# Edge sums as float32 products, one more picked group, and a later first load of edge features

### Which function is being tuned?

```python
h = jnp.maximum(_layernorm(x, axis=-1), 0.0)
x = x + _L0_gnn_ref(h, edge_index, ...)       # three layers with mean aggregation
h = jnp.maximum(_layernorm(x, axis=-1), 0.0)

def _mlp(x, W1, b1, W2, b2):
    return jax.nn.gelu(x @ W1 + b1, approximate=False) @ W2 + b2

# in the second network, x is h
messages = _mlp(x[src] + edge_attr, We1, be1, We2, be2)
aggregated = jax.ops.segment_sum(messages, dst, num_segments=x.shape[0])
return _mlp((1.0 + eps) * x + aggregated, Wu1, bu1, Wu2, bu2)
```

### What was edited?

The messages of a group are written once, in float32, and the edge sum is one float32 product for each tile and piece of the window, in place of two float32r products. VectorE's subtraction and ScalarE's second Gelu are gone, and the sum waits for ScalarE alone. Windows no longer begin and end at even nodes. Fifteen groups are picked in place of fourteen. The first load of edge features is issued behind the last store of the table, no longer ahead of it. The store of a finished chunk of nodes is issued a turn later (8 in place of 7).

```diff
--- before.py
+++ after.py
@@ -54,12 +54,10 @@
         self.FG = -(-(self.FT - 1) // self.FTG) + 1
         self.SLOPE = P * self.FTG * n_nodes / n_edges
         self.LAST = (self.FT - 1) * P * n_nodes / n_edges
-        self.ends = [e + e % 2 for e in self.node_end]
-        self.window = [(max(0, int(min(g * self.SLOPE, self.LAST)) - self.MARGIN - 1) // 2 * 2,
-                        min(self.ends[-1], int((g + 1) * self.SLOPE) + self.MARGIN + 4) // 2 * 2)
-                       for g in range(self.FG)]
+        self.window = [(max(0, int(min(g * self.SLOPE, self.LAST)) - self.MARGIN - 1),
+                        min(n_nodes, int((g + 1) * self.SLOPE) + self.MARGIN + 3)) for g in range(self.FG)]
         self.W = max(hi - lo for lo, hi in self.window)
-        self.SHARES = 14
+        self.SHARES = 15
         reach = self.FG - 2 * self.FTG
         self.picked = [self.FTG - 1 + i * (reach - self.FTG + 1) // (self.SHARES - 1) for i in range(self.SHARES)]
         self.node_group = [max(g for g in range(self.FG) if self.window[g][0] < e) for e in self.node_end]
@@ -100,8 +98,8 @@
 
     def pieces(self, g):
         lo, hi = self.window[g]
-        return [(c, max(lo, self.cols(c)[0]), min(hi, self.ends[c])) for c in range(self.NC)
-                if max(lo, self.cols(c)[0]) < min(hi, self.ends[c])]
+        return [(c, max(lo, self.cols(c)[0]), min(hi, self.node_end[c])) for c in range(self.NC)
+                if max(lo, self.cols(c)[0]) < min(hi, self.node_end[c])]
 
     def blocks(self, c):
         return range(c * self.NBC, min(self.NB, (c + 1) * self.NBC))
@@ -248,7 +246,7 @@
     AHEAD, OH_AHEAD = 2, 2
     SELECT = 8
     CENTRE = NP * NB // 2
-    TAKE, MIX, SUM, UP, ACTIVE, DOWN, ADD, STORE = 2, 3, 4, 4, 4, 5, 6, 7
+    TAKE, MIX, SUM, UP, ACTIVE, DOWN, ADD, STORE = 2, 3, 4, 4, 4, 5, 6, 8
     END = G + STORE + 1
     FLAG, KEEP = 12, 13
     with ExitStack() as ctx:
@@ -296,10 +294,8 @@
         work = sb("work", [P, 2, CHUNK])
         c25 = sb("c25", [P, N], U8)
         flag, worst = sb("flag", [P, 4]), sb("worst", [P, 8])
-        WIDTH = -(-(N + s.DW) // 4) * 4
-        by_node = slab("counts_slab", NB * WIDTH)
-        flat = k["counts_slab"][:, 0:NB * WIDTH]
-        adj = flat.rearrange("p (b n) -> p b n", n=WIDTH)
+        adj = sb("adj", [P, NB, -(-(N + s.DW) // 4) * 4], U8)
+        flat = adj[:, :, :].rearrange("p b n -> p (b n)")
         by_slot = slab("region", 14336)
         region = k["region"][:, :]
         wide = placed_at("wide", [P, WIDE, CHUNK], F32R, by_slot)
@@ -321,10 +317,8 @@
 
         rows, o = carve(flat, 0, (RW, T * D), F32)
         pre, o = carve(flat, o, (PR, T * D), F32)
-        message = placed_at("message", [P, MS, 2, T * D], F32R, by_node + o)
-        o += MS * 2 * T * D * 4
-        onehot = placed_at("onehot", [P, OH, T, W], F32R, by_node + o)
-        o += -(-OH * T * W * 4 // 32) * 32
+        msg, o = carve(flat, o, (MS, T * D), F32)
+        onehot, o = carve(flat, o, (OH, T, W), F32)
         aT, o = carve(flat, o, (2, CHUNK), F32)
         order, o = carve(flat, o, (2, NT), I32)
         order_gt, o = carve(flat, o, (NT,), F32)
@@ -375,8 +369,7 @@
         src_in = [sem(f"src_in{i}") for i in range(2)]
         ea_in = [sem(f"ea_in{i}") for i in range(EA)]
         gathered = [sem(f"gathered{i}") for i in range(RW)]
-        z_ready, pre_ready = sem("z_ready"), sem("pre_ready")
-        rounded, msg_ready = sem("rounded"), sem("msg_ready")
+        z_ready, pre_ready, msg_ready = sem("z_ready"), sem("pre_ready"), sem("msg_ready")
         oh_ready, agg_done, taken = sem("oh_ready"), sem("agg_done"), sem("taken")
         node_mixed, node_summed, up_mixed, up_active, down_mixed, node_added, stored = (
             sem("node_mixed"), sem("node_summed"), sem("up_mixed"), sem("up_active"), sem("down_mixed"),
@@ -560,13 +553,11 @@
             sp.dma_start(group_ends[:, :, :].rearrange("a b g -> a (b g)"), t["group_ends"]).then_inc(tile_in, 16)
             for c in range(NC):
                 b = s.blocks(c)
-                if c == NC - 1:
-                    sp.wait_ge(dense_done, LAYERS * NC)
-                    load_edges(0)
                 sp.wait_ge(rows_kept, c + 1)
                 sp.dma_start(table[b[0] * NP:(b[-1] + 1) * NP, :].rearrange("(b p) d -> p b d", p=NP),
                              grows[0:NP, c % 2, 0:len(b) * D].rearrange("p (b d) -> p b d", d=D)
                              ).then_inc(rows_out[c % 2], 16)
+            load_edges(0)
             for i in range(2):
                 sp.dma_start(src_rows[:, i, :], src_columns(i)).then_inc(src_in[i], 16)
             sp.dma_start(dst_tile[:, :], t["dst_tiles"]).then_inc(dst_tile_in, 16)
@@ -898,13 +889,6 @@
                     in1=dst_abs[:, s.tile(g):s.tile(g) + n].rearrange("p (n a) -> p n a", a=1).to_broadcast(shape),
                     op0=ALU.add, op1=ALU.is_equal).then_inc(oh_ready, 1)
 
-            def message_rest(g):
-                w = s.tiles(g) * D
-                whole = z_group(g) if g in s.picked else pre[:, s.by_rows(g) % PR, 0:w]
-                dve.wait_ge(rounded, g + 1)
-                dve.tensor_tensor(message[:, g % MS, 1, 0:w], whole, message[:, g % MS, 0, 0:w].bitcast(F32),
-                                  ALU.subtract).then_inc(msg_ready, 1)
-
             def source_offsets(i):
                 if i == 0:
                     dve.wait_ge(placed, 2)
@@ -1031,9 +1015,6 @@
                             dve.wait_ge(msg_ready, s.of_ordinal(r - PR) + 1)
                         dve.tensor_tensor(pre[:, r % PR, 0:w], z_group(g), rows[:, r % RW, 0:w],
                                           ALU.add).then_inc(pre_ready, 1)
-                if 1 <= g <= G:
-                    message_rest(g - 1)
-                if g < G:
                     for i, b in s.selections(g + 1):
                         select_sources(i, b)
                 if g == 0:
@@ -1184,12 +1165,11 @@
                         act.wait_ge(agg_done, g - MS + 1)
                     if g in s.picked:
                         act.wait_ge(flipped, s.picked.index(g) + 1)
-                        act.copy(message[:, g % MS, 0, 0:w], z_group(g)).then_inc(rounded, 1)
+                        act.copy(msg[:, g % MS, 0:w], z_group(g)).then_inc(msg_ready, 1)
                     else:
-                        summands = pre[:, s.by_rows(g) % PR, 0:w]
                         act.wait_ge(pre_ready, s.by_rows(g) + 1)
-                        act.activation(message[:, g % MS, 0, 0:w], summands, ACT.Gelu)
-                        act.activation(summands, summands, ACT.Gelu).then_inc(rounded, 1)
+                        act.activation(msg[:, g % MS, 0:w], pre[:, s.by_rows(g) % PR, 0:w], ACT.Gelu
+                                       ).then_inc(msg_ready, 1)
 
         @block.tensor
         def _(pe):
@@ -1430,12 +1410,9 @@
                     if opens and c >= AG:
                         pe.wait_ge(taken, c - AG + 1)
                     for j in range(s.tiles(g)):
-                        for p in range(2):
-                            ins = pe.matmul(agg_ps(c, lo, hi), message[:, g % MS, p, j * D:(j + 1) * D],
-                                            onehot[:, g % OH, j, at_lo:at_lo + hi - lo],
-                                            start=opens and j == 0 and p == 0,
-                                            stop=g == s.node_group[c] and j == s.tiles(g) - 1 and p == 1,
-                                            skip_group_check=True)
+                        ins = pe.matmul(agg_ps(c, lo, hi), msg[:, g % MS, j * D:(j + 1) * D],
+                                        onehot[:, g % OH, j, at_lo:at_lo + hi - lo], start=opens and j == 0,
+                                        stop=g == s.node_group[c] and j == s.tiles(g) - 1, skip_group_check=True)
                 ins.then_inc(agg_done, 1)
 
             for g in range(AHEAD):
```

### What did one profiled run look like?

How to read it: one execution, slowest core, us unless ns; L and a number is a source line. 1 busy time by engine, 2 the same in 40 slices (tenths; PEclk the granted TensorE clock), 3 DMA queues, 4 the chain that set the end, 5 groups by cost and what they waited for, 6 DMA issues and landing times.

```text
span 1049.2 us, 14817 instructions
## 1 busy us (share of the span) xinstructions
PE 880.5 (84%) x4846; PEld 678.3 (65%) x4846; DVE 625.6 (60%) x1886; ACT 372.1 (35%) x665; POOL 429.0 (41%) x455
## 2 busy tenths in 40 slices
PE   4888999999999999645949896897797985887876
PEld 2544555558788777544838675676676865776775
DVE  8799999954544555445826565375465654654622
ACT  3666777735555554111302221122222221212221
POOL 1000000001222323476867666666656765665720
PEclk9889999999999999876958997896898886888956
DMA  3200101100000000562323333232323323232310
GB/s 126 60 2 13 12 12 12 13 10 1 1 1 2 20 11 20 117 170 63 109 73 113 94 115 103 83 118 81 108 74 113 113 75 111 83 104 79 104 42 15
DMA packets 37374, 67.52 MB, mean 64 GB/s; under 512 B 14673, under 2 KB 24876, under 8 KB 37164
## 3 DMA queue, kind: packets, MB, share of 16 engines
q1 hardware_dynamic: 25772, 42.89, 13.7%
q0 software_dynamic: 11520, 23.62, 8.8%
HBM read 63.18 MB, written 3.30 MB: 63 GB/s over the span
## 4 chain that ended last, share of the span: by engine, by line
PE 68%; issue 11%; DVE 10%; another core or an unknown queue 5%; ACT 2%; DMA 2%; POOL 0%; ACTq 0%; SPq 0%; DVEq 0%
PE f_ps L1390 14%; PE f_ps L1335 13%; PE f_ps L1434 10%; PE f_ps L1328 8%; PE f_ps L1376 8%; PE f_ps L1212 3%; PE f_ps L1205 2%; PE f_ps L1302 2%; DVE f_select L924 1%; PE f_ps L1264 1%; DVE f_counts_slab L1032 1%; DVE f_region L701 1%; DVE f_message L905 1%; DVE f_region L699 1%
## 5 line engine op out<-in xcount | busy, mean ns | idle before, releaser
L649 POOL DMA_INDIRECT f_counts_slab<-table,f_by_edge x360 | 377.0, 1047 | 203.7 <-issue 105.5
L1390 PE MATMUL f_ps<-f_select,f_pair 125*128 125x512 f32 x700 | 210.2, 449 | 15.4 <-issue 7.9
L924 DVE TENSOR_SCALAR f_select<-f_offset 128x512 fp32r<-128x512 f16 x350 | 134.8, 437 | 118.2 <-PE f_ps L1390 69.9
L634 POOL CAST f_wide<-f_counts_slab 125x500 fp32r<-125x500 uint8 (+1 forms) x70 | 40.6, 580 | 361.7 <-ACT f_counts_slab L1067 216.0
L1434 PE MATMUL f_ps<-f_onehot,f_message 128*128 128x96 f32 (+18 forms) x984 | 148.1, 293 | 46.2 <-issue 36.5
L1434 PEld LDWEIGHTS f_ps<-f_onehot,f_message 128*128 128x128 f32 x984 | 146.9, 219 | 57.3 <-issue 45.4
L1390 PEld LDWEIGHTS f_ps<-f_select,f_pair 125*128 125x128 f32 x700 | 143.7, 213 | 59.6 <-issue 20.1
L1335 PE MATMUL f_ps<-f_wide,f_pair 125*128 125x500 f32 (+1 forms) x700 | 162.5, 385 | 1.6 <-DVE f_wide L758 0.6
L1191 ACT ACTIVATE f_message<-f_counts_slab 128x512 fp32r<-128x512 f32 (+1 forms) x91 | 57.0, 626 | 272.3 <-DVE f_counts_slab L1032 202.2
L1376 PE MATMUL f_ps<-f_We,f_region 128*128 128x128 f32 x720 | 128.4, 325 | 23.1 <-issue 17.7
L1067 ACT CAST f_counts_slab<-f_ps 128x500 f32 x213 | 126.1, 592 | 55.6 <-PE f_ps L1212 41.4
(11 more groups left out here) (149 smaller groups left out, 814.0 us busy)
## 6 DMA issues: line engine op xcount, KB each, us to landing
f_region<-in_edge_attr_T SPq DMA_DIRECT2D x34, 768.0 KB
f_counts_slab<-table,f_by_edge POOLq DMA_INDIRECT x360
f_src_rows<-in_src_row SPq DMA_DIRECT2D x14, 256.0 KB
f_counts_slab<-inv SPq DMA_DIRECT2D x1, 1562.5 KB
table<-f_region SPq DMA_DIRECT2D x6, 250.0 KB
out<-f_xT SPq DMA_DIRECT2D x6, 250.0 KB
f_rcntT<-inv SPq DMA_DIRECT2D x5, 250.0 KB, 4.5
f_xT<-in_xT SPq DMA_DIRECT2D x1, 812.5 KB, 6.2
```

The source lines that it names most:

```text
L649: pool.indirect_dma_start(out=rows[:, r % RW, j * D:(j + 1) * D], out_offset=None, in_=table, in_offset=bass.IndirectOffsetOnAxis(ap=table ...
L924: dve.tensor_scalar(select[:, u % SELECT, :], offset[:, i % 2, :], float(b * NP - CENTRE), None, ALU.is_equal).then_inc(select_ready, 1)
L1390: ins = pe.matmul(z_columns(g), chosen[0:NP, p, b, :], select[0:NP, u % SELECT, :], start=b == 0 and p == 0, stop=b == NB - 1 and p == 1, ...
```

### What were the times without the change?

| | before |
|---|---|
| median of 3 runs | 1042.74 us (1033.48 to 1056.01) |
| the profiled execution's own time | 1051.2 us |
| its span | 1049.2 us |
| mean granted TensorE clock | 0.873 |
| TensorE busy (products) | 880.5 us (84%) |
| VectorE busy | 625.6 us (60%) |
| ScalarE busy | 372.1 us (35%) |
| GpSimd busy | 429.0 us (41%) |

### What happened to the run time?

Change in run time: -1.3%.

| | before | after |
|---|---|---|
| median of 42 runs | 1044.77 us (1031.09 to 1057.78) | 1030.14 us (1016.43 to 1040.44) |
| span of the profiled execution | 1049.2 us | 1027.4 us |
| mean granted TensorE clock | 0.873 | 0.903 |
| VectorE busy | 625.6 us | 575.2 us |
| ScalarE busy | 372.1 us | 325.8 us |

The changed kernel is faster by 1.35%: ratio 0.9865, 95% interval 0.984 to 0.989. The medians differ by 14.6 us. In this document a ratio compares the runs within 1.5% of the fastest of their kernel, while a median is of all its runs, so the two need not agree to the last half per cent.

What follows compares the result with a forecast made beforehand. The prediction took TensorE to set most of the edge stage's pace, with holes. Its terms, 1 - 20 - 3 + 9 = -13 us, gave 1029 us, range 1006 to 1052.

Steps and rivals of the forecast that it cites:

- the kind of product: Edge sums on TensorE: one float32 product in place of two float32r products, +1 us in all, between -3 and +5.
- waits of TensorE behind VectorE's subtraction: Edge stage: TensorE's sums no longer held up by VectorE's subtraction, credited with 20 us, an estimate.
- the earlier table rows: Table rows no longer queue behind 768 KB of edge features, credited with 3 us.
- mostly hidden: Edge stage: VectorE's subtraction, 0.68 us per group, and one Gelu per group were said to be mostly hidden.
- the order of waits: Subtraction stood behind the next group's addition, which waits for its gather, so TensorE's sum hung one gather later; 20 us credited.
- such holes: TensorE's waits in the edge stage: 3.5 and 4.1 us for the subtraction, 25.6 us for nothing named; 20 us credited.
- The rival by way of the gathers: Theory from the experiments: VectorE's subtraction makes GpSimd's gathers longer; the prediction gave it no chance.
- The fifteenth share: Fifteenth picked group: 50 more select products, 13 us, less 1 us of mixing, four of 360 gathers freed; together +9 us.

### Why was the prediction right in its total and wrong in its terms?

The forecast was 1029 us and the measured median 1030.14 us, 14.6 us less than before. The sum was +1 us for the kind of product, -20 us for waits of TensorE behind VectorE's subtraction, -3 us for the earlier table rows and +9 us for the fifteenth picked group. The total was right by luck, as errors of both signs cancelled. With fourteen picked groups in the changed kernel the gain was 14.0 us by the medians (1045.3 to 1031.27 us) and 1% by the ratio (0.9907). The forecast for that part was 22 us (1 - 20 - 3), too much by a third or more, and the +9 us weren't there.

**The main cause is VectorE's subtraction, 0.68 us in each turn.** With an unread subtraction of the same size put back into the changed kernel, behind the addition and behind its old wait for ScalarE, the time was 1046.31 us (ratio to before 1.0034, 0.9982 to 1.0086). The whole gain is gone, though in the code TensorE waits for nothing more than in the changed kernel. With an unread second Gelu on ScalarE instead it was 1029.14 us, so ScalarE's share doesn't show. How much the subtraction is worth is less certain than that it counts. Without its wait for ScalarE it left 1036.05 us (0.9896, 0.9835 to 0.9957), 7.6 us over the kernel with the bare wait. With both subtraction and Gelu back the median was 1043.22 us, but the ratio 0.9911 (0.9822 to 1.0) still holds a gain. So the subtraction accounts for some half of the gain at least, and with its wait for all of it.

**The step that failed: that the subtraction was "mostly hidden" and that the gain lay in the order of waits.** The prediction said that the subtraction stood behind an addition that waits for a gather, so that TensorE's sum hung on the gather one group later. In the kernel with the unread subtraction behind its wait, TensorE's sum was free of that order, and there was no gain (1046.31 us). So the order gives nothing that the work doesn't take back. With the subtraction moved ahead of the addition in the kernel before, no gain was seen either (1047.35 us), but the interval of the ratio (0.9876 to 1.0045) would allow 1%, and the move delays the addition. Some 1% is left when only the subtraction's time is put back, without its wait (0.9896); what brings that is open, and the order may have part in it. The 25.6 us that the sums waited for nothing named were still 23.0 us after the change, so crediting 20 us of such holes was not borne out. TensorE's named waits for the subtraction were 7.6 us in the same stretch, and those did go.

**Why an engine that is busy half of the time can cost that much.** In each turn VectorE's chain is the one-hot tile, the addition, the subtraction, and then the select matrices that TensorE takes. In the trace of before there are turns, behind a pause, in which VectorE runs without a gap; they are 3.05 us long, 0.60 us of it the step of the subtraction. Three variants of the changed kernel put time or a wait into that chain. The wait for the Gelu alone cost nothing (1028.47 us), the subtraction without the wait brought 1036.05 us, and an addition made twice, with the unread copy ahead of the one that GpSimd and ScalarE wait for, 1053.67 us. TensorE's wait for select matrices, in one profile of each, was 1.3 us in the changed kernel, 0.9 with the bare wait, 3.6 with the free subtraction, 10.3 with the subtraction behind its wait and 16.8 with the addition made twice. That is the order of their times; with subtraction and Gelu both back it was only 3.3 us, at a median of 1043.22 us. So this wait is a part of the path, not all of it. That the double addition costs most because it delays the result that the others wait for is argued from the order of the code. Why the subtraction cost less without its wait (1036.05 against 1046.31 us) is open.

**TensorE's clock went along, and no run holds it fixed.** Its mean granted clock was 0.898 over 44 executions of the changed kernel and 0.878 over 50 of the kernel before. It was 0.888 with the new sums and fourteen picked groups, 0.888 with the old sums and fifteen, and 0.890 with the unread subtraction behind its wait. So a part of each gain may come by way of the clock; whether it is cause or result of the shorter waits is not shown.

**The rival by way of the gathers doesn't explain the times.** Kernels with the subtraction do have longer gathers: 1047 ns on average before, 1080 with the unread one, 1025 in the changed kernel. But the longest of all, 1100 ns, belong to the 1036.05 us kernel, and the slowest kernel, 1053.67 us, has 1040 ns.

**The fifteenth share, forecast at +9 us, costs nothing that can be measured.** The changed kernel with fourteen picked groups took 1031.27 us against 1030.14 us with fifteen. The kernel before with fifteen took 1034.85 us (ratio 0.996, 0.990 to 1.0019), which excludes +9 us. Either comparison leaves room for a gain of some 0.4% (0.996 here; 0.9865 against 0.9907), not clear of noise. The 50 select products are there, 750 records after and 700 before, 220.1 us against 210.2 us, but four gathers of 1.25 us each from start to start are gone. The step that failed was to charge the products' whole time as if TensorE never waited, though the prediction itself said that it had holes. That they now fill such idle time fits the numbers but was not tried by itself. The prediction's terms, 13 us less 1, give 12; the other 3 us it took off for the gathers without saying so.

**The kind of product, forecast at +1 us and between -3 and +5, was right as far as the traces show.** Eight records of edge sums take 1.03 us at the upper clock where they took 0.99 us, and 1.85 us at the lower one where they took 1.92 us. The sums' busy time fell from 148.1 to 139.9 us with a higher mean clock.

**The table rows, forecast at -3 us, brought nothing that can be seen.** Between the issue of the last store of the table and the first gather lie 5.7 us before (429.3 to 435.0 us) and 2.8 us after (431.7 to 434.5 us). That is the 3 us; but the store itself was issued 2.4 us later in the trace of after, so the gather starts only 0.5 us earlier, and the next pause ends at the same time: TensorE takes the sums up again at 482.34 us in one trace and 482.75 us in the other. This is from the traces alone; the load's place wasn't tried by itself.

The single pair of traces shows 21.8 us, 7 more than the medians. About half lies behind the last gather, which starts at 1009.9 us of 1049.2 and at 999.4 us of 1027.4: 39.3 and 28.0 us. TensorE's mean clock behind it was 0.59 before and 0.80 after. How much of that comes from the change a single pair can't tell.

### What carries over to other kernels?

An engine that is busy 55% of a stage is not free when its work stands in the chain of each turn: here 0.68 us per turn over 105 turns cost 17 us together with its wait (1046.31 against 1029.14 us in one session) and 8 us without it, and some 0.6 us per turn on ScalarE showed no cost. To price work on a half-busy engine, look at the turns in which it runs without a gap, and put unread work of the same size into the kernel, once with its old waits and once without, and the waits alone. When a forecast is a sum of terms of both signs, try the terms singly, as a right total shows little of them.

### What did the runs show of the hardware?

Pauses of 4 to 20 us come back in both kernels, in which VectorE and ScalarE stand still and TensorE starts an instruction only every 0.7 to 1.4 us, while GpSimd issues gathers at 1.25 us each. This one is from the timeline of after:

```profile
992.16 0.33 PE L1413 MATMUL f_ps<-f_adj 128*128 128x94 f32 x1 [0.45 <-issue]
...
995.00 0.32 PE L1413 MATMUL f_ps<-f_adj 128*128 128x94 f32 x1 [1.08 <-issue]
...
997.77 0.75 PE L1413 MATMUL f_ps<-f_adj 128*128 128x94 f32 x3 [1.08 <-issue]
...
997.96 0.59 ACT L1168 COPY f_adj<-f_ps 128x512 f32<-128x512 f32 x1 [8.86 <-remote]
...
999.42 1.01 POOL L640 DMA_INDIRECT f_adj<-table,f_by_edge  x1 [4.25 <-DVE f_adj L1016]
```

The eight records of this sum, 1.03 us elsewhere, last from 992.16 to 998.5 us. All engines go on within some 3 us of the moment at which GpSimd stops, 995.2 us here (994.22 + 0.95); its next gather then waits for VectorE's addition. What holds them up is not shown. The windows of after around it have the clock:

```profile
992.00:995.00 3.00, 0.92 (x3) 0.51 (x4) 0.01 (x1) 0.00 (x0) 2.39 (x3) 1.00 0.28 66
998.00:1003.00 5.00, 5.00 (x26) 5.00 (x26) 3.24 (x6) 1.81 (x3) 1.01 (x1) 0.52 0.40 118
1003.00:1008.00 5.00, 5.00 (x48) 5.00 (x47) 1.31 (x5) 1.26 (x2) 0.00 (x0) 1.00 0.02 5
```

Behind the pause, in which TensorE was idle two thirds of the time, the granted clock is 0.52, near the lower level of 1.2 GHz, and fully busy TensorE starts 26 records in 5 us; one window later, at 2.4 GHz, 48.

Gathers were slowest beside VectorE work with both operands in SBUF: 1080 and 1100 ns on average with the unread subtraction, 1040 ns with the unread addition that takes one from PSUM, 1025 ns with neither. The Trainium skill (SBUF — State Buffer, "Who interferes with whom") says that a VectorE instruction with two SBUF inputs contends with GpSimd instructions that read SBUF, and infers that tensor_tensor, the form of this subtraction, leaves the generation of DMA descriptors alone. The first half agrees in direction with these means. The second, an inference of the page, they don't bear out: the instructions that issue gathers took 26 us more in all with the free unread subtraction (391.5 - 365.1). Which part of such an instruction grew isn't shown.
